# A graph kernel in three layers: row loads of layer 1 split over two engines, its Y in paired f32 matmuls, a second place for one group of layer 0

**Profile.** How to read it: one execution, slowest core, us unless ns; L and a number is a source line. 1 busy time by engine, 2 the same in 40 slices (tenths; PEclk the granted TensorE clock), 3 DMA queues, 4 the chain that set the end, 5 groups by cost and what they waited for, 6 DMA issues and landing times.

```text
span 10276.7 us, 178961 instructions
## 1 busy us (share of the span) xinstructions
PE 4477.1 (44%) x38502; PEld 3253.0 (32%) x38601; DVE 5355.0 (52%) x19831; ACT 2249.7 (22%) x5858; POOL 7548.9 (73%) x8087
## 2 busy tenths in 40 slices
PE   4488888884444444444444443222222222222222
PEld 3366666662222222222222222222222222222222
DVE  9866666666667767767767765222222222222222
ACT  7855555551111111111111111000000000000000
POOL 6667777766777777777777776777777777777777
PEclk8899999996666666666666666555555555555555
DMA  3244444445444444444444443111111111111112
GB/s 89 63 139 149 147 147 147 148 136 171 146 149 143 145 149 143 145 148 139 149 148 141 147 148 120 30 29 29 29 29 29 29 29 29 29 29 29 29 29 41
DMA packets 534216, 1014.18 MB, mean 99 GB/s; under 512 B 242660, under 2 KB 289268, under 8 KB 532964
## 3 DMA queue, kind: packets, MB, share of 16 engines
q1 hardware_dynamic: 256500, 746.14, 20.0%
q0 software_dynamic: 251296, 259.66, 13.1%
q10 hardware_dynamic: 25872, 2.47, 0.3%
HBM read 557.66 MB, written 454.36 MB: 98 GB/s over the span
## 4 chain that ended last, share of the span: by engine, by line
POOL 64%; issue 24%; PE 5%; DVE 5%; ACT 1%; DMA 1%; POOLq 0%; DVEq 0%; SPq 0%; ACTq 0%
POOL rows L895 35%; POOL w_raw L895 28%; DVE ystage L1643 2%; PE block_ps L1399 1%; PE y_ps L1313 1%; ACT scr L1048 1%; PE y_ps L1391 1%; DVE onehot L1678 1%; PE sums_ps L1364 1%; DVE w_parts L1826 0%; DVE w_room L1826 0%; PE signs_ps L1313 0%; DMA rows<-h_table,idx_st 0%; DMA y_table<-ystage 0%; POOLq L496 0%
## 5 line engine op out<-in xcount | busy, mean ns | idle before, releaser
L895 POOL DMA_INDIRECT rows<-y_table,idx_st x3136 | 2961.6, 944 | 1036.6 <-issue 1036.6
L895 POOL DMA_INDIRECT w_raw<-y_table,idx_st x3163 | 2986.7, 944 | 964.9 <-issue 964.9
L1749 DVE TENSOR_SCALAR rr<-rr 128x64 f32<-128x64 f32 x198 | 41.3, 209 | 4073.5 <-PE block_ps L1341 4073.5
L1510 PE MATMUL sums_ps<-onehot,rows 128*64 128x64 f32 x6468 | 755.2, 313 | 2632.6 <-DMA rows<-y_table,idx_st 2557.9
L1510 PE MATMUL sums_ps<-w_raw 128*64 128x64 f32 x6424 | 751.4, 314 | 2542.0 <-DMA w_raw<-y_table,idx_st 2505.4
L895 POOL DMA_INDIRECT rows<-h_table,idx_st x1386 | 1323.9, 955 | 554.2 <-issue 435.3
L1510 PEld LDWEIGHTS sums_ps<-onehot,rows 128*64 128x64 f32 x6468 | 702.7, 222 | 2712.5 <-DMA rows<-y_table,idx_st 1607.7
L1510 PEld LDWEIGHTS sums_ps<-w_raw 128*64 128x64 f32 x6424 | 704.9, 224 | 2615.7 <-issue 2094.1
L999 ACT ACTIVATE idx_st<-edges 128x11 int32 (+1 forms) x714 | 140.7, 211 | 5545.0 <-PE sums_ps L1510 3061.9
L1688 DVE TENSOR_SCALAR_CACHE_REDUCE w_parts<-edges,step_key 128x384 bf16<-128x384 f32 x1568 | 850.7, 605 | 15.6 <-DVE step_key L1668 15.6
L1292 PE MATMUL y_ps<-scr,hT 128*128 128x512 bf16 (+1 forms) x2574 | 728.3, 428 | 111.7 <-ACT hT L1009 93.7
(11 more groups left out here) (238 smaller groups left out, 7495.9 us busy)
## 6 DMA issues: line engine op xcount, KB each, us to landing
y_table<-ystage SPq DMA_DIRECT2D x396, 768.0 KB
edges<-key_row SPq DMA_DIRECT2D x198, 832.0 KB
rows<-y_table SPq DMA_DIRECT2D x9408, 0.2 KB
y_table<-ystage SPq DMA_DIRECT2D x198, 608.0 KB
w_raw<-y_table ACTq DMA_DIRECT2D x6272, 0.2 KB
w_parts<-key_row SPq DMA_DIRECT2D x99, 832.0 KB
w_raw<-y_table,idx_st POOLq DMA_INDIRECT x3163
rows<-y_table,idx_st POOLq DMA_INDIRECT x3136, 2.5
```

The lines of the kernel that those rows point to most:

```text
L895: pool.indirect_dma_start(out=rows_of(l, u)[:, j, k, 0:D], out_offset=None, in_=table, in_offset=bass.IndirectOffsetOnAxis(ap=idx_of(l, u, ...
L1510: ins = nc.tensor.matmul(sums_ps[u][0:width, c:c + W], rows_of(l, u)[:, j, k, 0:width], onehot_of(l, u)[:, j, k, :], start=False, stop=False)
```

**Timings so far.**

| what | value |
|---|---|
| median of 3 runs | 10283.37 us (10282.08 to 10284.79) |
| the profiled execution: its own time, its span | 10278.55 us, 10276.7 us |
| POOL busy in the span | 7548.9 us (73%) |
| VectorE, TensorE, ACT busy | 5355.0, 4477.1, 2249.7 us |
| chain that ended last, by engine | POOL 64%, issue 24%, PE 5%, DVE 5% |

**Computes.**

```python
h = maximum(layernorm(x), 0)                    # layer 0
x = x + segment_sum((h * out_deg**-0.5)[src], dst) * in_deg**-0.5
h = maximum(layernorm(x), 0)
for l in range(2):                              # layers 1 and 2
    seg = dst * 65 + edge_type
    mean = segment_sum(h[src], seg) / maximum(count(seg), 1)       # [n, 65, 64]
    conv = relu(einsum('nrd,rdk->nk', mean, W[l]) + h @ root[l] + bias[l])
    h = conv + relu(h @ res_W[l] + res_b[l])
out = x + h
```

**Modification.**

- In layers 1 and 2 alike SP now loads the last tile of group 0 of the even step and ACT that of the odd step (`by_rows`), 128 rows each in a pair of steps. SP fetches the row indices for a pair earlier than before, ACT in the first step of the pair before.
- Layer 1's Y: h is written twice into 128 partitions in one VectorE operation, without the split into bf16 parts; each chunk of columns is one f32 matmul over 64 of the 128 rows, upper and lower half in turn, into four banks of PSUM (`transform1`, `whole_chunk`, `emit_y1`). The weights go whole into `scr`, and VectorE's split of them at the end of layer 0 is gone.
- In layer 0, group 0 of odd steps has a place of its own (`odd_rows`), and POOL no longer waits for TensorE before it gathers a group 0.
- The last seven turns of layer 0 that follow its loop come in another order: gather turns (1) and turns without a gather (0) were 1, 0, 0, 1, 1, 1, 1 and are 1, 0, 1, 1, 0, 1, 1.
- In the last step of layer 1, Y of that step is computed after its group 0, in one piece.

```diff
 
+        odd_rows = w_scr[:, YW:YW + K * (D + 1)].rearrange("p (k d) -> p k d", k=K)
+
+        def group_rows(l, u, j):
+            if l == 0 and u == 1 and j == 0:
+                return odd_rows
+            return rows_of(l, u)[:, j, :, :]
...
-            return l == ROW_LAYER or l == 1 and u == 0
+            return l >= 1
...
-        LEAVING = turns_from(0, 1 + BODIES * BG, 1 + BODIES * BH, (1,) + (0,) * ALONE + (1,) * (LAST - 1), 0)
+        leaving = []
+        for k in range(LAST):
+            between = max(LAST - 1, 1)
+            leaving += [1] + [0] * (-(-ALONE * (k + 1) // between) + (-ALONE * k // between) if k < between else 0)
+        assert sum(leaving) == LAST and len(leaving) == LAST + ALONE
...
+                def load_whole_weights():
                     sp.wait_ge(w1_saved, 48)
                     for half in (0, D):
-                        sp.dma_start(w_scr[half:half + D, 0:YW], w1_table).then_inc(w_loaded[1], 16)
+                        sp.dma_start(scr[half:half + D, 0:YW], w1_table).then_inc(w_loaded[1], 16)
...
-                    per_step = 32 if l == 1 else ROW_HALF
                     wait_alone(sp, agg_done[l], 1)
                     load_row_idx(sp, 0, 0, 0)
+                    if l == 1:
+                        load_whole_weights()
                     wait_alone(sp, row_placed[0], loads)
-                    load_rows(sp, mybir.EngineType.SP, l, 0, 0, 2 * per_step)
-
-                    def sp_step(i, u, more):
+                    load_rows(sp, mybir.EngineType.SP, l, 0, 0, P)
+
+                    load_row_idx(sp, 0, 1, 0)
...
-                                load_rows(sp, mybir.EngineType.SP, l, 0, u * per_step + n * (per_step // 2), per_step // 2)
-
-                        if more and u == 0:
-                            load_row_idx(sp, 0, i + 1, 0)
+                                load_rows(sp, mybir.EngineType.SP, l, 0, u * ROW_HALF + n * (ROW_HALF // 2), ROW_HALF // 2)
...
                         next_rows(1)
+                        if two_more and u == 1:
+                            load_row_idx(sp, 0, i + 2, 0)
...
             pool.wait_ge(hist_done, ET // K + 4)
+            for v in range(2):
+                pool.wait_ge(slots_saved[v], (GROUPS + 1 - v) // 2 * 16)
+            pool.memset(odd_rows, 1.0).then_inc(rows_centred, 1)
             pool.memset(flat(rows), 1.0).then_inc(rows_centred, 1)
-            pool.wait_ge(rows_centred, 1)
+            pool.wait_ge(rows_centred, 2)
...
                         wait_alone(pool, idx_staged[l], q + 1)
-                        wait_alone(pool, agg_done[l], q + 1)
+                        if l or j:
+                            wait_alone(pool, agg_done[l], q + 1)
                         for k in pool_tiles(l, u, j, tiles):
                             pool.indirect_dma_start(
-                                out=rows_of(l, u)[:, j, k, 0:D], out_offset=None, in_=table,
+                                out=group_rows(l, u, j)[:, k, 0:D], out_offset=None, in_=table,
                                 in_offset=bass.IndirectOffsetOnAxis(ap=idx_of(l, u, j)[:, k:k + 1], axis=0))\
...
-            def copy_whole_hT(s, v, turned):
-                act.wait_ge(hT_done[0], s + 1 + 1)
-                nc.scalar.activation(hT_whole[v], turned, ACT.Relu).then_inc(hT_ready[0], 1)
+            def copy_whole_hT(s, v, turned, l=0):
+                act.wait_ge(hT_done[l], s + 1 + 1)
+                nc.scalar.activation(hT_whole[v], turned, ACT.Relu).then_inc(hT_ready[l], 1)
+
+            def emit_y1(s, u, i, parts=range(YG)):
+                for g in parts:
+                    if g == 0:
+                        copy_whole_hT(s, 0, turned_late, 1)
+                    n = YG * u + g
+                    act.wait_ge(y_saved[1][n % 2], (i * YG + n // 2 + 1) * 16)
+                    for c in range(g * SG, min(g * SG + SG, YC)):
+                        act.wait_ge(y_done[1], s * YC + c + 1)
+                        o = (c - g * SG) * BANK
+                        nc.scalar.activation(ystage[:, n % 2, o:o + y_cols(c)],
+                                             y_banks[(YC * u + c) % 4][:, 0:y_cols(c)], ACT.Copy).then_inc(y_read[1], 1)
...
                     place_rows(0, loads)
-                    if l == 1:
-                        for slot in range(2):
-                            n = YG * NBK
-                            act.wait_ge(y_saved[l - 1][slot], 16 * ((n + 1 - slot) // 2 + 1))
-                        wait_alone(act, row_placed[0], loads)
-                        load_rows(act, mybir.EngineType.Activation, l, 0, P - 2 * ACT_ROWS, 2 * ACT_ROWS)
-                    if l == ROW_LAYER:
-                        for slot in range(2):
-                            n = YG * NBK
-                            act.wait_ge(y_saved[l - 1][slot], 16 * ((n + 1 - slot) // 2 + 1))
-                        load_row_idx(act, 1, 0, 1)
-                        place_rows(1, 1)
-                        wait_alone(act, row_placed[1], 1)
-                        load_rows(act, mybir.EngineType.Activation, l, 1, 0, ROW_HALF)
+                    for slot in range(2):
+                        n = YG * NBK
+                        act.wait_ge(y_saved[l - 1][slot], 16 * ((n + 1 - slot) // 2 + 1))
+                    load_row_idx(act, 1, 0, 1)
+                    place_rows(1, loads)
+                    wait_alone(act, row_placed[1], loads)
+                    load_rows(act, mybir.EngineType.Activation, l, 1, 0, ROW_HALF)
...
                     def act_step(i, u, last=False):
                         s = i * 2 + u
                         more = not isinstance(s, int) or s + ahead < S
 
                         def next_rows(n):
-                            if l == ROW_LAYER and (more or u == 0):
+                            if more or u == 0:
...
                             place_rows(0, i + loads + 1)
-                            if l == ROW_LAYER:
-                                load_row_idx(act, 1, i + 1, 1)
-                            else:
-                                wait_alone(act, row_placed[0], i + loads + 1)
+                            load_row_idx(act, 1, i + 1, 1)
                         stage_ahead(0)
                         next_rows(0)
-                        shared_rows(0)
                         stage_ahead(1)
                         for n, g in enumerate(Y_AFTER[1], 1):
                             if l < 2:
-                                emit_y(l, s, u, i, (g,))
+                                emit_y1(s, u, i, (g,))
                             next_rows(n)
-                        shared_rows(1)
                         stage_ahead(2)
+                        if l < 2:
+                            emit_y1(s, u, i, Y_AFTER[2])
                         if last:
                             read_sums(l, S, 1)
-                        if l < 2:
-                            emit_y(l, s, u, i, Y_AFTER[2])
                         next_rows(3)
-                        if l == ROW_LAYER and u == 0 and more:
-                            place_rows(1, i + 2)
-                            wait_alone(act, row_placed[1], i + 2)
+                        if u == 0 and more:
+                            place_rows(1, i + loads + 1)
+                            wait_alone(act, row_placed[1], i + loads + 1)
                         if last and l < 2:
                             for s in TAILS:
-                                emit_y(l, s, s % 2, S // 2)
+                                emit_y1(s, s % 2, S // 2)
...
 
-            def turn_whole_h(s, turned):
-
-                pe.wait_ge(h_ready[0], s + 1 + 1)
-                nc.tensor.transpose(turned, h_twice, ident[:, :]).then_inc(hT_done[0], 1)
-
-            def whole_chunk(s, c, v, at):
+            def turn_whole_h(s, turned, l=0):
+
+                pe.wait_ge(h_ready[l], s + 1 + 1)
+                nc.tensor.transpose(turned, h_twice, ident[:, :]).then_inc(hT_done[l], 1)
+
+            def whole_chunk(s, c, v, at, l=0):
 
                 if at + c >= 4:
-                    pe.wait_ge(y_read[0], s * YC + c - 2)
+                    pe.wait_ge(y_read[l], s * YC + c - 2)
+                elif l == 1 and c == 0:
+                    pe.wait_ge(y_read[1], s * YC + 1)
+                w_whole = w_raw if l == 0 else scr
                 lastc = c == YC - 1
                 half = 0 if lastc else (at + c) % 2 * D
                 n, bank = y_cols(c), y_banks[(at + c) % 4]
                 ins = nc.tensor.matmul(bank[:, 0:n], hT_whole[v][half:half + D, :],
-                                       w_raw[half:half + D, c * BANK:c * BANK + n], start=True, stop=not lastc)
+                                       w_whole[half:half + D, c * BANK:c * BANK + n], start=True, stop=not lastc)
                 if lastc:
                     o = R * D - c * BANK
                     ins = nc.tensor.matmul(bank[:, o:o + 2 * D], ones[:, :], brow[:, D:3 * D],
```

(82 more changed lines are left out.)

**Effect.** Faster: a run takes 0.94% less time than it did.

The changed kernel takes 10185.76 us (median of 4 runs, 10182.67 to 10189.79) beside 10282.73 us for the kernel before: ratio 0.9906, 95% interval [0.9889, 0.9923], 97 us faster. The direction and the range held; the 136 us of the sum did not, 39 us of them are missing.

A forecast was written before the change was run, and what follows sets the result against it. The prediction took POOL to bound the places where the change acts. It summed 61 us from layer 1 and 50 plus 25 us from layer 0 to 136 us, forecasting 10147 us, between 10105 and 10200.

The forecast's parts named there:

- the 136 us of the sum: Whole kernel: total gain forecast, 61 us from layer 1 plus 50 and 25 us from layer 0, giving 10147 us.
- 49 gathers fewer, 61 us: Layer 1: POOL keeps 64 of 65 tiles per pair of steps; 49 gathers of 1.25 us leave the path.
- SP and ACT keep up: Layer 1: each issues 128 rows per pair, 42 of 80 us, as layer 2 does, so both should keep up.
- POOL unbroken: Layer 2 already has these row loads with POOL's gathers uninterrupted; layer 1 was expected to keep up likewise.
- off the path, but for a few microseconds: Layer 1: f32 Y and three fewer VectorE operations gain nothing except a few microseconds where the layer ends.
- 50 us for the place of its own: Layer 0: the own place removes some twelve short POOL waits for TensorE, about 6.2 us every four turns.
- 25 for the order of the last turns: Layer 0: the new order removes most of POOL's single 33.5 us wait before the last turns, about 25 us.
- The way to the other side: Layer 1: late ACT indices stall POOL some 4 us a step; about 10540 us; chance of slower 0.04.

**Why the prediction was right in direction and too high in its sum.**

The main cause of the measured gain is layer 0: layer 1 starts 83.4 us earlier, and the whole kernel is 97 us faster. The main cause of what is missing is that the rows which ACT now loads in layer 1 give back nearly all that they save: POOL's gathers of that layer take 56.9 us less, and the pause before layer 2 takes 43.0 us more, so that 13.8 of the 61 us forecast for layer 1 arrived. Layer 0 came 8 us above its terms, which hides part of that shortfall. With ACT's tile alone given back to POOL the kernel took 10185.26 us, the same as the changed kernel's 10185.76: layer 1's gathers took 3964.0 us again, as in the kernel before, and the pause was 22.2 us instead of 73.4.

- **49 gathers fewer, 61 us.** POOL's part came as counted: the gathers of layer 1 take 56.9 us less. Of the 4 us left over, some 2 are waits longer than the usual 0.3 us between gathers, and some 2 come from gathers of 944.9 ns in the mean instead of 944.2. But little of that reached the time, because POOL no longer sets the pace of layer 1, as the next step shows.
- **"SP and ACT keep up", argued from 42 us of issue in a pair's 80 and from layer 2.** This is the step that failed. The 42 us left out the reading of the row addresses between batches: the first 128 rows of layer 1 took SP 50.96 us. Even so the sum leaves room, but the work is a round: TensorE needs the last row before it closes group 0, ACT stages indices and loads rows only after that, and in layer 1, unlike layer 2, ACT's evictions of Y and TensorE's chunks of Y lie between the batches. The round took 79.9 us for a pair of steps where POOL's gathers take 80.0. Layer 2, which was the argument, has no Y, and there TensorE stays 13.7 us behind POOL with the same row loads. In layer 1 the chain that ended last, which is followed back from the last instruction to what released each one, runs through the row loads of ACT and SP (55% of it between 2400 and 6200 us) and no longer through POOL's gathers (74.6% before). POOL never stopped for long, so the forecast "POOL unbroken" came true, while TensorE fell behind by 59.9 us instead of 15.5 and had to finish alone when POOL was done. A gain at the engine that bounds a layer is only a gain as long as that engine goes on bounding it.
- **The f32 Y "off the path, but for a few microseconds".** With ACT's tile back, f32 Y and the new order of the last step shortened the pause by 8.2 us, so the size fits. But the term was mis-seen: with the new row loads put on the kernel before, and its bf16 Y in two banks, the kernel took 10460.3 us, 182 us slower than before. There TensorE waited 233 us in 1000 for ACT to empty a bank, and layer 1, up to the first gather of layer 2, took 4166 us instead of the changed kernel's 3981. This gap cannot be put down to f32, to the four banks or to the end of layer 1 singly; they were changed together.
- **Layer 0, 50 us for the place of its own and 25 for the order of the last turns.** 75 was forecast and 83.4 came. POOL's own waits look like the two terms: the short ones fell from 82.7 us in all to 17.4, the long one from 33.48 to 8.49. But with the place alone undone the kernel took 10249.15 us, 63 more, and with the order alone undone 10187.6 us, 2 more and within the spread of the runs. Without the place, the new order and the small rest of the change still start layer 1 20.6 us earlier than before, so the two overlap. The two waits of one engine were added as separate terms; that their sum came close is in part luck.
- **The way to the other side** (ACT stages indices too late, POOL stalls some 4 us in a step) hardly happened with f32 Y, but it did with bf16 Y: there layer 1's gathers took 4080.7 us, where the same gathers without stalls took 3904.3 us (in the changed kernel with each eviction of Y cut to 8 columns), 176 us in 98 steps or 1.8 us a step. In the changed kernel such waits came to some 2 us in the whole layer.

The Trainium skill, page "DMA: Bandwidth & Descriptors", section "Issuing engines are not separate DMA queues", says that starting DMAs from several engines saves only the sequencer's time to initiate them, which is usually small beside the transfer. For a single load this trace agrees: a row of 256 bytes took about 0.32 us to issue, and from the issue of a batch's last row to TensorE's use of it the chain has 4.8 us. But 64 rows lie in every step of both engines: on ACT four batches of 16 took 21.1 us of a step of 38.0, and with the reading of the addresses such issue makes up 55% of layer 1's chain.

**What to carry to other kernels.**

When work is moved from the bounding engine to others, follow the dependence round of those others through one step, with its waits, rather than adding their busy time; if the round is as long as the step, the consumer falls behind, and the saving is paid back where the layer ends. Read the distance between producer and consumer at the start and the end of a layer: waits of the producer do not show it while buffers last. The chain that ended last shows at once whether the producer still sets the pace. Two remedies for waits of one engine overlap, and each has to be undone alone before its share is known.

**What was not expected of the hardware.**

A row of 256 bytes loaded by a plain DMA with a register address cost its queue about 0.32 us (5.18 us for 16), and with the row addresses read into registers between the batches SP's first 128 rows of layer 1 took 50.96 us, beside 1.25 us of POOL's time for the same 128 rows in one indirect gather. POOL's gather stayed at 944 to 945 ns although both other queues issued twice as many rows in layer 1.
